# Random-feature products of q on quarters of TensorE's array, two pairs of heads per batch

**Profiler page.** How to read it: one execution, slowest core, us unless ns; L and a number is a source line. 1 busy time by engine, 2 the same in 40 slices (tenths; PEclk the granted TensorE clock), 3 DMA queues, 4 the chain that set the end, 5 groups by cost and what they waited for, 6 DMA issues and landing times.

```text
span 744.8 us, 10571 instructions; the slowest of 8 cores (742.4 to 744.8 us)
## 1 busy us (share of the span) xinstructions
PE 730.8 (98%) x3976; PEld 347.8 (47%) x3976; DVE 281.5 (38%) x402; ACT 209.0 (28%) x335; POOL 19.1 (3%) x38
## 2 busy tenths in 40 slices
PE   8989999999899999999999999999999999999998
PEld 3475555553344444444444444444444444444443
DVE  5486155553575756353013923013013013013013
ACT  3466344446624433210220210210210210210310
POOL 3010000000000000001000000000000000000000
PEclk9999999999999999999999999999999999999999
DMA  8993302726012317038533600033600000013014
GB/s 204 223 245 60 58 2 32 123 53 107 0 30 29 58 32 139 0 58 128 98 51 63 114 0 1 1 57 57 114 1 1 0 1 1 0 57 150 20 57 170
DMA packets 27168, 48.29 MB, mean 65 GB/s; under 512 B 18544, under 2 KB 18672, under 8 KB 24304
## 3 DMA queue, kind: packets, MB, share of 16 engines
q0 software_dynamic: 4896, 25.51, 20.9%
q1 hardware_dynamic: 22080, 22.04, 10.6%
q10 hardware_dynamic: 144, 0.07, 0.1%
HBM read 60.54 MB, written 8.39 MB: 93 GB/s over the span
## 4 chain that ended last, share of the span: by engine, by line
PE 94%; DVE 2%; issue 1%; ACT 1%; DMA 1%; DVEq 0%; SPq 0%; ACTq 0%
PE P L527 30%; PE P L547 30%; PE P L464 8%; PE P L328 7%; PE P L476 7%; PE P L302 6%; DMA xr<-x 1%; PE P L342 1%; PE P L353 1%; PE P L438 1%; PE T L280 1%; PE P L399 1%; DVE bnst L788 1%; PE P L288 1%; DVE ub L802 0%
## 5 line engine op out<-in xcount | busy, mean ns | idle before, releaser
L982 DVE TENSOR_TENSOR xr<-xr,P 128x1024 f32<-128x1024 f32 x63 | 76.9, 1221 | 312.5 <-PE P L547 312.5
L527 PE MATMUL P<-uT,w_a 128*128 128x512 bf16 x512 | 112.3, 379 | 0.0
L527 PE MATMUL P<-uT,wo_bf 128*128 128x512 bf16 x512 | 111.2, 379 | 0.0
L736 ACT ACTIVATE h_odd<-P,b_sb 128x1024 bf16<-128x1024 f32 x32 | 35.6, 1114 | 182.7 <-PE P L527 182.7
L736 ACT ACTIVATE wq_bf<-P,b_sb 128x1024 bf16<-128x1024 f32 x32 | 35.6, 1113 | 158.2 <-PE P L527 158.2
L527 PEld LDWEIGHTS P<-uT,wo_bf 128*128 128x128 bf16 x512 | 50.2, 98 | 60.3
L527 PEld LDWEIGHTS P<-uT,w_a 128*128 128x128 bf16 x512 | 50.1, 98 | 60.2
L476 PE MATMUL P<-uT,wq_bf 128*128 128x512 bf16 x256 | 60.2, 379 | 0.0
L302 PE MATMUL P<-uT,wk_bf 128*128 128x512 bf16 (+1 forms) x320 | 58.3, 336 | 0.9 <-ACT k L605 0.7
L464 PE MATMUL P<-wo_bf,qp 128*128 128x512 bf16 x256 | 57.3, 379 | 1.0 <-DVE qp L903 0.8
L328 PE MATMUL P<-wv_bf,uT 128*128 128x512 bf16 x256 | 57.8, 379 | 0.0
(11 more groups left out here) (85 smaller groups left out, 520.6 us busy)
## 6 DMA issues: line engine op xcount, KB each, us to landing
xr<-x SPq DMA_DIRECT2D x16, 512.0 KB, 10.4
w_a<-w POOLq DMA_DIRECT2D x8, 1024.0 KB, 13.2
out<-xr SPq DMA_DIRECT2D x15, 512.0 KB, 2.7
wo_bf<-w POOLq DMA_DIRECT2D x4, 1024.0 KB, 13.7
w_c<-w POOLq DMA_DIRECT2D x4, 1024.0 KB, 16.3
wk_bf<-wk POOLq DMA_DIRECT2D x8, 256.0 KB, 14.6
wv_bf<-wv POOLq DMA_DIRECT2D x2, 1024.0 KB, 14.4
wq_bf<-wq POOLq DMA_DIRECT2D x2, 1024.0 KB, 9.0
```

Of the source, the lines that this page charges most:

```text
L527: ins = t.matmul(bank(lo + r), w[:, (ic % 4) * 1024 + dc * 128:(ic % 4) * 1024 + (dc + 1) * 128], uT[:, ch * 4096 + dc * 512:ch * 4096 + ( ...
L736: s.activation(out=h[blk % 2][:, ic * 1024:(ic + 1) * 1024], in_=PP[(ic + 1) % 2][:], func=AF.Relu, bias=b1s[:, i:i + 1]).then_inc(a_h, 1)
L982: v.tensor_add(xt(g), xt(g), PP[lo // 2][:]).then_inc(d_o, 1)
```

**Starting point.**

| | before |
|---|---|
| median of 3 runs | 746.82 us |
| profiled execution | 746.74 us, span of the slowest core 744.8 us |
| spans of the 8 cores | 742.4 to 744.8 us |
| PE busy | 730.8 us (98%), 3976 instructions |
| DVE busy | 281.5 us (38%) |
| ACT busy | 209.0 us (28%) |
| chain that ended last | PE 94%, DVE 2%, issue 1%, ACT 1%, DMA 1% |
| PE clock granted | 0.999 to 1.0 of full speed on all cores |
| products of q and features, L399 | 32 products of 512 columns, 379 ns each |
| products of squares of q, L411 | 32 products of 512 columns on 32 array columns each |

**Computes.**

```python
def _feature_map(x, rf):
    proj = jnp.einsum('bhnd,fd->bhnf', x, rf) / jnp.sqrt(jnp.float32(NUM_FEATURES))
    norm = jnp.linalg.norm(x, axis=-1, keepdims=True)
    return jnp.exp(proj - norm)
...
q_prime = _feature_map(q, random_features)
k_prime = _feature_map(k, random_features)
kv = jnp.einsum('bhnf,bhnd->bhfd', k_prime, v)
normalizer = jnp.einsum('bhnf,bhf->bhn', q_prime, k_prime.sum(axis=2))
out = jnp.einsum('bhnf,bhfd->bhnd', q_prime, kv)
out = out / (normalizer[..., None] + 1e-06)
out = jnp.transpose(out, (0, 2, 1, 3)).reshape(b, n, HIDDEN)
return jnp.einsum('bnh,oh->bno', out, w_out) + b_out
...
x = x + _L0_attn_ref(_layernorm(x, axis=-1), ...)
x = x + _L0_ffn_ref(_layernorm(x, axis=-1), ...)
```

**Change tried.** The random-feature matrix is stored twice in `rf2`: block-diagonal as before, and with the blocks off the diagonal. `projq` now treats two pairs, `p` and `p + 1`, in four matmuls of 64 rows by 64 columns of the array, one for each head: even pairs keep their order of heads in the output, odd pairs swap them. It runs after groups 2, 4 and 6 and at the end of a stage, and signals once for both pairs. The features of k, the placement of `kvb` and `scols`, and the constants by head follow the swap; the copies to `kvb` become two for each engine.

```diff
...
+    rf2_h = nc.dram_tensor("rf2", [128, 256], F32, kind="ExternalInput").ap()
...
+        rf2b = sbuf("rf2_bf", [128, 256], BF16)
@@ -245,7 +247,7 @@
             for i in range(2):
                 w1(i, W1s[0][i][:])
 
-            g.wait_ge(p_pj, 32)
+            g.wait_ge(p_pj, 16)
             g.wait_ge(p_nq, 4)
             for i in range(2):
                 w2(i, W2s[0][i][:])
@@ -340,7 +342,8 @@
                 t.wait_ge(a_k, kn(c, 7, 1))
                 for p in range(8):
                     ins = t.matmul(PP[1][:, p * 128:(p + 1) * 128],
-                                   kb[c][:, p * 512 + s4 * 128:p * 512 + (s4 + 1) * 128], rf2b[:],
+                                   kb[c][:, p * 512 + s4 * 128:p * 512 + (s4 + 1) * 128],
+                                   rf2b[:, (p % 2) * 128:(p % 2 + 1) * 128],
                                    start=True, stop=True)
                 ins.then_inc(p_p, 1)
                 free[2] = free[3] = [(d_kpre, g + 1)]
@@ -393,11 +396,19 @@
                         kvks(g - 1, 1)
 
             def projq(c, p):
-                b = 2 + p % 2
-                take(b)
-                t.wait_ge(a_q, c * 8 + p + 1)
-                t.matmul(bank(b), rf2b[:], q_c[:, p * 512:(p + 1) * 512], start=True, stop=True).then_inc(p_pj, 1)
-                free[b] = [(a_qp, c * 8 + p + 1)]
+
+                take(2, 3)
+                t.wait_ge(a_q, c * 8 + p + 2)
+                for u in range(2):
+                    for a in range(2):
+                        o = u if a == 0 else 1 - u
+                        ins = t.matmul(bank(2 + a)[64 * o:64 * (o + 1), :],
+                                       rf2b[64 * u:64 * (u + 1), 128 * a + 64 * o:128 * a + 64 * (o + 1)],
+                                       q_c[64 * u:64 * (u + 1), (p + a) * 512:(p + a + 1) * 512],
+                                       start=True, stop=True, tile_position=(64 * u, 64 * o))
+                ins.then_inc(p_pj, 1)
+                free[2] = [(a_qp, c * 8 + p + 1)]
+                free[3] = [(a_qp, c * 8 + p + 2)]
 
             def nqprod(c):
 
@@ -441,8 +452,8 @@
             def mprod(p):
                 take(6, 7)
                 if p == 0:
-                    t.wait_ge(a_kvb, 1)
-                    t.wait_ge(d_kvb, 1)
+                    t.wait_ge(a_kvb, 2)
+                    t.wait_ge(d_kvb, 2)
                 if p % 4 == 0:
                     t.wait_ge(m_wo[p // 4], 16)
                 for r in range(2):
@@ -478,12 +489,12 @@
                                        start=dc == 0, stop=dc == 7)
                     ins.then_inc(p_q, 1)
                     free[b] = [(a_q, c * 8 + j + 1)]
-                    if j > 0:
-                        projq(c, j - 1)
+                    if j in (2, 4, 6):
+                        projq(c, j - 2)
                     if c == 0:
                         if j == 0:
                             kvks(NT - 1, 4)
-                            free[6] = free[7] = [(a_kvb, 1), (d_kvb, 1)]
+                            free[6] = free[7] = [(a_kvb, 2), (d_kvb, 2)]
                         if j >= 3:
                             mprod(j - 3)
                     elif c == 1:
@@ -499,7 +510,7 @@
                             rb(c - 1, 2 * (j - 3))
                             rb(c - 1, 2 * (j - 3) + 1)
                 if c < 2:
-                    projq(c, 7)
+                    projq(c, 6)
                     nqprod(c)
 
             def wostage(c):
@@ -507,7 +518,7 @@
                 for s4 in range(4):
                     wo(4 * c + s4, 4 + 2 * (s4 % 2))
                     if s4 == 0 and c > 0:
-                        projq(c + 1, 7)
+                        projq(c + 1, 6)
                         nqprod(c + 1)
                     if s4 == 1:
                         den(c + 1)
@@ -667,7 +678,7 @@
                 s.copy(out=q_c[:, j * 512:(j + 1) * 512], in_=bank(j % 2)).then_inc(a_q, 1)
 
             def qexp(c, p):
-                s.wait_ge(p_pj, c * 8 + p + 1)
+                s.wait_ge(p_pj, c * 4 + p // 2 + 1)
                 s.activation(out=qp[c % 2][:, p * 512:(p + 1) * 512], in_=bank(2 + p % 2), func=AF.Exp,
                              scale=0.125).then_inc(a_qp, 1)
 
@@ -700,13 +711,17 @@
                     if c == 0 and j == 0:
                         s.wait_ge(p_kv, NT)
                         s.wait_ge(d_kz, 2)
-                        s.copy(out=kvb[0:64, :].rearrange("p (a f) -> p a f", a=8)[:, :, 0:64],
-                               in_=PP[3][0:64, :].rearrange("p (a f) -> p a f", a=8)[:, :, 0:64]).then_inc(a_kvb, 1)
+                        for a in range(2):
+                            s.copy(out=kvb[0:64, :].rearrange("p (i a f) -> p i a f", i=4, a=2)
+                                   [:, :, a, 64 * a:64 * (a + 1)],
+                                   in_=PP[3][0:64, :].rearrange("p (i a f) -> p i a f", i=4, a=2)
+                                   [:, :, a, 64 * a:64 * (a + 1)]).then_inc(a_kvb, 1)
                     if c == 1 and j == 0:
                         rows(0)
                     if c >= 2 and j == 0:
                         ln(16 + 4 * (c - 2) + 3)
-                    if j > 0:
+                    if j in (2, 4, 6):
+                        qexp(c, j - 2)
                         qexp(c, j - 1)
                     if c == 0 and j >= 3:
                         mcopy(j - 3)
@@ -715,11 +730,13 @@
                     if c == 1 and j == 1:
                         recip(0)
                 if c < 2:
+                    qexp(c, 6)
                     qexp(c, 7)
 
             def wostage(c):
                 n0 = 16 + 4 * c
                 if c > 0:
+                    qexp(c + 1, 6)
                     qexp(c + 1, 7)
                 rows(c + 1)
                 ln(n0)
@@ -919,9 +936,11 @@
                         if j == 0:
                             v.wait_ge(p_kv, NT)
                             v.wait_ge(d_kz, 2)
-                            v.tensor_copy(kvb[64:128, :].rearrange("p (a f) -> p a f", a=8)[:, :, 64:128],
-                                          PP[3][64:128, :].rearrange("p (a f) -> p a f", a=8)[:, :, 64:128]
-                                          ).then_inc(d_kvb, 1)
+                            for a in range(2):
+                                v.tensor_copy(kvb[64:128, :].rearrange("p (i a f) -> p i a f", i=4, a=2)
+                                              [:, :, a, 64 * (1 - a):64 * (2 - a)],
+                                              PP[3][64:128, :].rearrange("p (i a f) -> p i a f", i=4, a=2)
+                                              [:, :, a, 64 * (1 - a):64 * (2 - a)]).then_inc(d_kvb, 1)
                             ksum(NT - 1, 4)
                             v.wait_ge(d_ss, NT)
 
@@ -930,7 +949,7 @@
                                 for u in range(2):
                                     lo = 64 * u
                                     src = ssb[lo:lo + 64, :].rearrange("p (i a) -> p i a", a=2)[:, :, a:a + 1]
-                                    v.tensor_copy(sc_v[lo:lo + 64, :, a, :, 2 * a + u],
+                                    v.tensor_copy(sc_v[lo:lo + 64, :, a, :, 2 * a + (u if a == 0 else 1 - u)],
                                                   src.broadcast_to([64, 4, 8])).then_inc(d_sc, 1)
                         if j >= 3:
                             mcopy(j - 3)
@@ -1064,9 +1083,11 @@
     w1_h = np.ascontiguousarray(w1.reshape(8, 128, 8, 4, 128).transpose(1, 2, 3, 0, 4).reshape(128, 32768))
     w2_h = np.ascontiguousarray(w2.reshape(32, 128, 1024).transpose(1, 0, 2).reshape(128, 32768))
 
-    rf2 = np.zeros((128, 128), np.float32)
+    rf2 = np.zeros((128, 256), np.float32)
     rf2[0:64, 0:64] = rf.T
     rf2[64:128, 64:128] = rf.T
+    rf2[0:64, 192:256] = rf.T
+    rf2[64:128, 128:192] = rf.T
     obk = np.zeros((128, 128), np.float32)
     nqw = np.zeros((128, 64), np.float32)
     for a in range(2):
@@ -1075,11 +1096,11 @@
             nqw[64:128, 32 * a + 4 * r + 2 * a + 1] = 1.0
     expf = np.zeros((128, 1024), np.float32)
     for p in range(8):
-        obk[0:64, 16 * p + 2 * p] = 1.0
-        obk[64:128, 16 * p + 2 * p + 1] = 1.0
+        obk[0:64, 16 * p + 2 * p + p % 2] = 1.0
+        obk[64:128, 16 * p + 2 * p + 1 - p % 2] = 1.0
         row = 32 * (p // 2) + 2 * (p % 2)
-        expf[row, p * 128:p * 128 + 64] = 1.0
-        expf[row + 1, p * 128 + 64:(p + 1) * 128] = 1.0
+        expf[row + p % 2, p * 128:p * 128 + 64] = 1.0
+        expf[row + 1 - p % 2, p * 128 + 64:(p + 1) * 128] = 1.0
     bout_h = np.ascontiguousarray(np.broadcast_to(b_out[None, :], (128, 1024)))
     b2_h = np.ascontiguousarray(np.broadcast_to(b2[None, :], (128, 1024)))
     b1_h = np.ascontiguousarray(b1.reshape(32, 128).T)
```

(4 more changed lines are left out.)

**Estimate beforehand.** The prediction took TensorE as the bound (PE busy 98% of the span, 94% of the chain that ended last). Batches saved nothing and waits of 1.6 + 0.4 + 0.2 = 2.2 us gave 748.9 us, range 746.0 to 751.6.

**Outcome.** New time over old: 1.0041, so close to no change.

The changed kernel takes 749.62 us (median of 6 runs, 749.26 to 750.2) against 746.8 before: a ratio of 1.0041, 95% interval 1.003 to 1.0052. It is slower by 0.4%, 2.8 us. Runs in the slow state, in which the cores of a die are granted a lower clock, are left aside in every comparison: three of the six of the kernel before here (826 us and more), and single ones later on.

The account below looks back on a forecast made before the run.

Parts of the forecast that it names:

- new waits: PE's added waits in the q stages: 1.6 + 0.4 + 0.2 = 2.2 us of loss.
- The gain that the change was after: Quarters of a batch side by side in the q stages: some 0.43 us, what two slots cost; nothing saved.
- the price of the wait for the exp: Before the squares: batch about 0.5 us, exp 0.60, squares near 240.7; 1.0 less 0.2 makes 0.8 us, twice.
- the first stage: Before its squares: PE waits 0.3 us there already, so the loss is about 0.4 us.
- the single product that is gone ahead of the batch: Product no longer run before the squares at a stage's end: 0.2 us taken off the 1.0 us.
- The second stage: The existing 0.8 us wait for DVE before L464 takes up the new wait for the exp.
- a wait for a copy on VectorE: The 1.4 us wait at L449: the product removed ahead of it gives nothing back, 0.2 us of loss.
- The strongest rival: Quarters hardly cost anything: each batch saves 0.2 us, 3.2 in all, against 2.2 of waits; 745.8 us; no chance given.
- Quarters that run in two rounds: Rival for the batches in the q stages: two rounds instead of one, kernel at 752 us; no chance given.

**Why the loss was foreseen, and too small.**

The forecast was 748.9 us, 2.1 above the time before, from a loss of 2.2 us made up of new waits. The kernel took 749.6, which is 2.8 above and inside the range of 746.0 to 751.6, with 3.15 us lost in the traces' q stages. The cause was the right one, and the sum of the waits was 0.95 us too small.

- Main cause of the outcome. Pairs 6 and 7 of each stage now share a batch (the quarter products of two pairs, with one signal), and the product of squares behind it writes the bank that the exp of pair 6 must first read. PE waits 4.0 us for that exp, in four waits. With the squares in another bank, and every quarter still in place, the kernel took 746.76 us (ratio to before 1.0004); with the last two pairs again single products it took 747.11. With two full-array products in place of the quarters but the same batches, it took 750.41, with 3.9 us of the same waits. Not all of the 4.0 us is loss, because PE waited at some of these places before: the four stages lost 0.99, 0.25, 0.94 and 0.97 us, where 0.4, 0.2, 0.8 and 0.8 were forecast.
- The gain that the change was after was rightly put at nothing. A batch of quarters costs what two full-array products cost: forecast 0.43 us, measured 0.44. The forecast read that from the product of squares on quarters of the columns, which started 0.1 us late in the trace before. The quarters run side by side, but a late start of 0.10 us and 0.13 us more than a slot up to the next product eat the slot of 0.22 that this saves (a slot is the time from one full-array product to the next). So the waits had nothing to set against them.
- The step that failed is the price of the wait for the exp. In the third and fourth stages the forecast took 1.29 us from the end of the last full-array slot to the squares. Its own terms were 0.5 for the batch and 0.60 for the exp, which leaves 0.19 us for everything else. The trace has 1.47 us: 0.10 for the late start of the batch, 0.52 to the start of the exp, 0.60 for the exp, and 0.25 from its end to PE's next product. So the late start and the hand-over back to PE took 0.35 us, and each of the two stages lost some 0.15 us more than forecast.
- The largest miss in the same step is the first stage, 0.59 of the 0.95 us: the forecast took the loss of the others, 0.8 us, less the 0.3 that the squares waited there already, and put it at about 0.4. Measured over the stage are 0.99 us, of which 0.79 lie between the last product of q and features and the squares: 0.71 us before and 1.50 now, made up of 0.52 to the start of the exp, 0.60 for the exp and 0.38 to PE's next product. The forecast took off 0.2 us for the single product that is gone ahead of the batch. Here that gives nothing back: the batch waits for the copy of q's last pair and starts 0.99 us after the last group's slots, as late as the single product did before. Two exponentials in a row ahead of a copy that PE waits for cost 0.16 us more; with that copy put first, beside the other bank, the stage was 0.17 us shorter, too little to show in the kernel's time of 746.68 us. Three batches that are dearer than six slots account for about 0.03.
- The second stage was right. Its wait of nearly 1 us for the exp is hidden behind VectorE's scaling, for which PE had waited 0.8 us: the output product starts 0.47 us after that scaling ends before the change and 0.46 after it. With the squares in another bank this stage was as long as with the wait, 23.24 us. The forecast had 0.2 us for it, at a wait for a copy on VectorE that grows by what is taken out ahead of it; that wait grew from 1.4 to 1.7 us, and the stretch by 0.25.
- The strongest rival, quarters that cost nothing to enter and leave, would have given 745.8 us, which the stated range left out. It is ruled out by the 0.44 us of a batch and by the 746.76 us with the wait removed: even then the change is worth nothing that can be measured. Quarters that run in two rounds, 752 us, are ruled out by the 0.41 us that all four take together.

**What to carry to other kernels.**

When products are batched so that one signal stands for two, look at who next writes the banks that the batch fills: the exp that used to run behind the second product and the work between the two now lies bare, once per stage. Price such a wait from start to start in rows of the trace, with the hand-overs on both sides of the engine that empties the bank: beyond the batch's own 0.41 us and the exp's 0.60 they made 0.36 of the 1.37 us between batch and squares, and 0.49 of 1.50 in the first stage. And ask whether PE waits for something else at that place, since only the part beyond it is lost, and whether the time of a product taken out comes back at all. One round of quarters here saved one slot of 0.22 us and paid about as much on entering and leaving. By these numbers a second round before leaving would be the first to gain, some 0.2 us; that is an estimate, and no run here tried it.

**What was not expected of the hardware.**

- From the end of an exp on ScalarE to the start of the PE product that it releases, 0.25 us passed (0.38 in the first stage), where a copy on ScalarE released PE about 0.15 us after its end (copy at 202.01 for 0.58 us, batch at 202.74). Why they differ isn't settled.
- A batch of quarters delivers sooner than two full products (0.41 us against 0.59) although it holds PE's queue as long, 0.44 against 0.43 us. With full products in the batches, ScalarE's exp started 0.69 us after the start of the batch, with quarters 0.52.
- Going from quarters straight to the product on quarters of the columns cost no more than going to a full-array product: 0.34 us from start to start in both cases. The first was seen with the squares in another bank (239.27 to 239.61), the second in the changed kernel (171.07 to 171.41).
